# First expert stage over token rows sorted by expert in DRAM, 23 units of 512 rows, in place of all experts on all tokens

## The edit

The router's two choices of each token are made in stage a as groups become ready. A running count of the rows of each expert (a product with a triangular matrix of ones) gives every token its place in the region of its expert, and GpSimd scatters the normalised rows to a DRAM tensor by 64 indirect transfers of 128 rows. Each expert's rows are cut into units of 512, at most 23 in all, and VectorE computes which expert and which rows every unit has. In stage b GpSimd copies the weights of a unit's expert to a fixed buffer and gathers its rows; TensorE transposes them, makes the 12 products, and transposes the result back, which is stored to DRAM. Stage c gathers the two results of each token by 64 indirect transfers, multiplies them by their shares and adds them to the residual; the normalisation for stage c and its first keys, queries and values now come after the last unit. Weights of stage d are loaded and split in stage b instead of in stage a, and the first normalisation of stage a moves from GpSimd to VectorE.

```diff
+K = 2
+UNIT = GT
+NUNIT = NB * P * K // UNIT + E - 1
+REGION = NB * P + P
...
+        ROUTED = ((0, 1), (2, 3), (4, 5), (6,), (7,))
...
+            def scatter(g):
+                for t in range(g * TG, (g + 1) * TG):
+                    for k in range(K):
+                        q.indirect_dma_start(
+                            out=x_units, out_offset=bass.IndirectOffsetOnAxis(ap=x_rows[:, k, t:t + 1], axis=0),
+                            in_=xn_all[:, g, t % TG, :].bitcast(I32), in_offset=None).then_inc(s_scattered, 16)
...
+            q.wait_ge(r_tables, PAD)
+            q.indirect_dma_start(out=x_units, out_offset=bass.IndirectOffsetOnAxis(ap=pad_rows[0:32, 0:1], axis=0),
+                                 in_=pad_zero[:].bitcast(I32), in_offset=None).then_inc(s_scattered, 16)
...
+            def prefix(w):
+                k, c = routed_with(w)
+                if not c:
+                    return
+                n = len(c) * TG
+                pe.wait_ge(r_both, k + 1)
+                if k:
+                    pe.wait_ge(r_rows, k)
+                o = PRE[:, 320:320 + (n + 1) * E]
+                pe.matmul(o, tri_bf[:], both[:, 2 * TG - n:, :], start=True, stop=False, skip_group_check=True)
+                for i in range(n):
+                    ins = pe.matmul(PRE[:, 320 + (i + 1) * E:320 + (n + 1) * E], ones_bf[:],
+                                    both[:, 2 * TG - n + i, :].unsqueeze(1).broadcast_to([P, n - i, E]), start=False,
+                                    stop=(i == n - 1), skip_group_check=True)
+                ins.then_inc(r_at, 1)
...
+            def choose(k, c):
+                n = len(c) * TG
+                tiles = slice(c[0] * TG, c[0] * TG + n)
+                pick, tmp, rest = (ru[x][:, 0:n, :] for x in ("pick", "tmp", "rest"))
+                rankb = rank[:].unsqueeze(1).broadcast_to([P, n, E])
+                best = rc[:, 0:n]
+                def wide(t):
+                    return t.unsqueeze(2).broadcast_to([P, n, E])
+                for j, values in enumerate((logits[:, tiles, :], rest)):
+                    link(v.tensor_reduce(rm[:, j, tiles], values, AX.X, ALU.max))
+                    link(v.tensor_tensor(pick, values, wide(rm[:, j, tiles]), ALU.is_ge))
+                    link(v.tensor_tensor(tmp, pick, rankb, ALU.mult))
+                    link(v.tensor_reduce(best, tmp, AX.X, ALU.max))
+                    mine = chosen[:, j, tiles, :].bitcast(F32)
+                    link(v.tensor_tensor(mine, tmp, wide(best), ALU.is_equal))
+                    if j == 0:
+                        link(v.scalar_tensor_tensor(out=rest, in0=mine, scalar=TAKEN, in1=values, op0=ALU.mult,
+                                                    op1=ALU.add))
...
+            def place(k, c):
+                n = len(c) * TG
+                tiles = slice(c[0] * TG, c[0] * TG + n)
+                v.wait_ge(r_at, k + 1)
+                at = PRE[:, 320:320 + (n + 1) * E].rearrange("p (t e) -> p t e", e=E)
+                link(v.tensor_tensor(spread_at[:, 0:n, :], at[:, 0:n, :],
+                                     base_now[:].unsqueeze(1).broadcast_to([P, n, E]), ALU.add))
+                link(v.tensor_tensor(base_now[:], base_now[:], at[:, n, :], ALU.add))
+                for j in range(K):
+                    ins = v.tensor_tensor(at_[:, j, 0:n, :], chosen[:, j, tiles, :].bitcast(F32), spread_at[:, 0:n, :],
+                                          ALU.mult)
+                link(ins)
+                link(v.tensor_reduce(place_of[:, :, tiles], at_[:, :, 0:n, :], AX.X, ALU.add))
+                v.tensor_copy(x_rows[:, :, tiles], place_of[:, :, tiles]).then_inc(r_rows, 1)
...
+            def unit_table():
+                v.wait_ge(s_split, NG)
+                tt, bc3 = v.tensor_tensor, [P, NUNIT, E]
...
+                tt(unit_rows[:], tr["a"][:], tr["b"][:], ALU.min)
+                link(tt(tu["a"][:], tu["is"][:], per_expert(const("experts")), ALU.mult))
+                link(v.tensor_reduce(tr["b"][:], tu["a"][:], AX.X, ALU.add))
+                v.tensor_copy(unit_expert[:], tr["b"][:]).then_inc(r_tables, 1)
+                link(tt(t3.rearrange("p (u k) e -> p u k e", k=3), tu["is"][:].unsqueeze(2).broadcast_to([P, NUNIT, 3, E]),
+                        bias_in[:].unsqueeze(1).broadcast_to([P, NUNIT, 3, E]), ALU.mult))
+                v.tensor_reduce(unit_bias[:].rearrange("p u k -> p (u k)"), t3, AX.X, ALU.add).then_inc(r_tables, 1)
...
+            def token_rows():
+                v.tensor_tensor(re_[:], rm[:, 1, :], rm[:, 0, :], ALU.subtract).then_inc(r_diff, 1)
+                link(v.scalar_tensor_tensor(out=tb["delta"][:], in0=tb["from"][:], scalar=float(UNIT), in1=const("base"),
+                                            op0=ALU.mult, op1=ALU.subtract))
+                link(v.tensor_tensor(t64, chosen[:].bitcast(F32).rearrange("p k t e -> p (k t) e"),
+                                     tb["delta"][:].unsqueeze(1).broadcast_to([P, K * NB, E]), ALU.mult))
+                link(v.tensor_reduce(t65[:], t64, AX.X, ALU.add))
+                v.tensor_tensor(y_rows[:].rearrange("p k t -> p (k t)"), t65[:],
+                                place_of[:].rearrange("p k t -> p (k t)"), ALU.add).then_inc(r_tables, 1)
+                v.wait_ge(r_exp, 1)
+                link(v.tensor_scalar(rm[:, 0, :], re_[:], 1.0, None, ALU.add))
+                link(v.reciprocal(rm[:, 1, :], rm[:, 0, :]))
+                link(v.tensor_tensor(re_[:], re_[:], rm[:, 1, :], ALU.mult))
+                v.tensor_scalar(share[:, 1, :], re_[:], tg[:, 2:3], None, ALU.mult)
+                v.tensor_scalar(share[:, 0, :], rm[:, 1, :], tg[:, 2:3], None, ALU.mult).then_inc(r_tables, 1)
...
+                if u and routed_with(u)[1]:
+                    if u.c == 1:
+                        v.wait_ge(lg0.lg_copied, 1)
+                    v.wait_ge(lg0.lg_copied, u.c + 1)
+                    choose(*routed_with(u))
+            unrolled(step, 5, 4)
+            unit_table()
+            token_rows()
...
+        def hidden_buf(t, u):
+            k = 2 + 2 * (u % 3)
+            return t[:, k:k + 2, :]
+        def unit_w(u):
+            k = u % 4
+            return w_all[:, :, ROOM + k * EXPERT:ROOM + (k + 1) * EXPERT] if k < 2 else b_w[:, k - 2]
...
+            for u in range(NUNIT):
+                sp.wait_ge(b_yo_done, u + 1)
+                sp.dma_start(y_units[u * UNIT:(u + 1) * UNIT, :].rearrange("(p q) d -> p (q d)", q=TG),
+                             b_yo[:, u % 2, :]).then_inc(b_stored[u % 2], 16)
+                if u % 2 == 0 and u // 2 + 3 < NG:
+                    stage_weights(u // 2 + 3)
...
+        def pool_b(q):
+            blocks = x_units.rearrange("(r q) d -> r (q d)", q=TG)
+            def rows(u):
+                if u >= 3:
+                    q.wait_ge(b_xt, u - 2)
+                q.indirect_dma_start(out=b_x[:, u % 3, :].bitcast(I32), out_offset=None, in_=blocks,
+                                     in_offset=bass.IndirectOffsetOnAxis(ap=unit_rows[:, u:u + 1], axis=0)).then_inc(b_in[u % 3], 16)
+            def weights_of(u):
+                e = q.value_load(unit_expert[0:1, u:u + 1], min_val=0, max_val=E - 1)
+                if u >= 4:
+                    q.wait_ge(b_used, u - 3)
+                q.tensor_copy(unit_w(u), w_all[:, :, bass.ds(e * EXPERT + W12, EXPERT)]).then_inc(b_w_in, 1)
+            q.wait_ge(r_tables, UNITS)
+            q.wait_ge(s_split, NG)
+            weights_of(0)
+            weights_of(1)
+            q.wait_ge(r_tables, LATER)
+            q.wait_ge(s_scattered, 16 * (2 * NB + 1))
+            for u in range(3):
+                rows(u)
+            weights_of(2)
+            weights_of(3)
+            for u in range(3, NUNIT):
+                rows(u)
+                if u + 1 < NUNIT:
+                    weights_of(u + 1)
+                if u == 5:
+                    c_prepare["pool"](q)
+                if u % 2 == 0 and u < 4 + 2 * NG:
+                    i = u // 2 - 2
+                    cols = slice(DW0 + i * DPIECE, DW0 + (i + 1) * DPIECE)
+                    q.wait_ge(s_split_hi, NG + i + 1)
+                    q.tensor_tensor(w_lo[:, cols], stage_d[:, i % 2, :], w_hi[:, cols].bitcast(F32),
+                                    ALU.subtract).then_inc(s_split, 1)
...
+            def turn_in(u):
+                pe.wait_ge(b_in[u % 3], 16 * (u // 3 + 1))
+                if u >= 1:
+                    pe.wait_ge(b_xl, u)
+                for t in range(TG):
+                    ins = pe.transpose(XT[:, t * P:(t + 1) * P], b_x[:, u % 3, t * D:(t + 1) * D], ident[:])
+                ins.then_inc(b_xt, 1)
+            def hidden(u):
+                w = unit_w(u)
+                pe.wait_ge(b_xl, u + 1)
+                pe.wait_ge(b_w_in, u + 1)
+                if u >= 2:
+                    pe.wait_ge(b_relu, u - 1)
+                for c in range(HC):
```

(247 more changed lines are left out.)

498 lines of the change are left out of this document (219 added, 279 removed).

## The computation

```python
def _L0_ffn_ref(input, Wg, W1, b1, W2, b2):   # E = 8, D = 128, H = 256, TOP_K = 2
    logits = jnp.einsum('bsd,de->bse', input, Wg)
    probs = jax.nn.softmax(logits, axis=-1)
    top_vals, top_idx = jax.lax.top_k(probs, TOP_K)
    top_vals = top_vals / jnp.sum(top_vals, axis=-1, keepdims=True)
    onehot = jax.nn.one_hot(top_idx, E, dtype=input.dtype)
    mask = jnp.sum(onehot, axis=2)
    scores = jnp.sum(onehot * top_vals[..., None], axis=2)
    xm = input[None] * jnp.moveaxis(mask, -1, 0)[..., None]
    h = jax.nn.relu(jnp.einsum('ebsd,edh->ebsh', xm, W1) + b1[:, None, None, :])
    y = jnp.einsum('ebsh,ehd->ebsd', h, W2) + b2[:, None, None, :]
    return jnp.sum(y * jnp.moveaxis(scores, -1, 0)[..., None], axis=0)

x = x + jnp.tanh(g_xattn[0]) * _L0_xattn_ref(_layernorm(x), ctx_1024, ...)
x = x + jnp.tanh(g_ffn[0]) * _L0_ffn_ref(_layernorm(x), ...)
x = x + jnp.tanh(g_xattn[1]) * _L1_xattn_ref(_layernorm(x), ctx_1024, ctx_1024, mask, ...)
x = x + jnp.tanh(g_ffn[1]) * _L1_ffn_ref(_layernorm(x), ...)
```

## The kernel as it stood

| | |
|---|---|
| time, median of 3 runs | 716.37 us (715.62 to 718.01) |
| the profiled execution: its span | 713.0 us |
| TensorE (PE) busy | 636.3 us, 89%, 4,078 matmuls |
| weight loads (PEld) busy | 499.7 us, 70% |
| VectorE (DVE) busy | 541.7 us, 76% |
| ScalarE (ACT) busy | 428.6 us, 60% |
| GpSimd (POOL) busy | 119.0 us, 17%, 143 instructions |
| the chain of waits, by engine | PE 72%, DVE 15%, ACT 4%, issue 4%, POOL 2%, DMA 1% |
| DMA traffic | 29.38 MB, mean 41 GB/s |

### Profiler output for the unedited kernel

How to read it: one execution, slowest core, us unless ns; L and a number is a source line. 1 busy time by engine, 2 the same in 40 slices (tenths; PEclk the granted TensorE clock), 3 DMA queues, 4 the chain that set the end, 5 groups by cost and what they waited for, 6 DMA issues and landing times.

```text
span 713.0 us, 12515 instructions
## 1 busy us (share of the span) xinstructions
PE 636.3 (89%) x4078; PEld 499.7 (70%) x4078; DVE 541.7 (76%) x1235; ACT 428.6 (60%) x667; POOL 119.0 (17%) x143
## 2 busy tenths in 40 slices
PE   4766876999999999998599999999997799999996
PEld 3655664778778778776477767777765667788884
DVE  1666566889889879877578787787787569988885
ACT  3353331877777777775277776776775265555553
POOL 4756440110000000000500222022022100000000
PEclk9697655999999999999699999999999699999999
DMA  4422000000000000010244223323400000000000
GB/s 157 122 90 83 32 11 0 1 0 1 2 0 0 0 0 0 0 53 29 70 106 129 81 73 106 101 69 87 118 2 1 0 1 8 24 16 15 15 16 29
DMA packets 23708, 29.38 MB, mean 41 GB/s; under 512 B 3313, under 2 KB 17522, under 8 KB 23666
## 3 DMA queue, kind: packets, MB, share of 16 engines
q1 hardware_dynamic: 23666, 28.84, 14.0%
HBM read 19.99 MB, written 8.85 MB: 40 GB/s over the span
## 4 chain that ended last, share of the span: by engine, by line
PE 72%; DVE 15%; ACT 4%; issue 4%; POOL 2%; DMA 1%; SPq 0%; DVEq 0%; POOLq 0%; ACTq 0%
PE psum L414 13%; PE psum L416 13%; PE psum L415 13%; PE psum L1290 5%; PE psum L1305 3%; DVE c_mx L1461 3%; PE psum L1280 2%; DVE c_sm L1467 2%; PE psum L362 2%; PE psum L557 2%; PE psum L1281 2%; PE psum L957 2%; PE psum L1636 2%; PE psum L576 1%; PE psum L1330 1%
## 5 line engine op out<-in xcount | busy, mean ns | idle before, releaser
L414 PE MATMUL psum<-xh,w_hi 128*128 (+1 forms) x248 | 102.6, 414 | 0.4 <-ACT b_hr L1023 0.4
L1402 ACT ACTIVATE c_pt<-psum 77x512 f32<-77x512 f32 x128 | 74.7, 586 | 46.9 <-PE psum L1290 46.9
L415 PE MATMUL psum<-xl,w_hi 128*128 (+1 forms) x248 | 99.1, 400 | 0.0
L416 PE MATMUL psum<-xh,w_lo 128*128 (+1 forms) x248 | 98.9, 399 | 0.0
L1023 ACT ACTIVATE b_hr<-psum,b1s 128x512 f32<-128x512 f32 x128 | 80.8, 685 | 15.6 <-PE psum L416 15.5
L907 DVE TENSOR_TENSOR b_hl<-b_hs,b_hh 128x1024 fp32r<-128x1024 f32 x64 | 78.2, 1221 | 15.5 <-ACT b_hh L901 15.5
L1083 DVE TENSOR_TENSOR b_hs<-b_hr,psum 128x1024 f32<-128x1024 f32 x64 | 77.8, 1215 | 14.6 <-ACT b_hr L1023 13.0
L901 ACT ACTIVATE b_hh<-b_hs 128x1024 fp32r<-128x1024 f32 x64 | 67.9, 1061 | 33.2 <-PE psum L416 33.1
L1290 PE MATMUL psum<-ident,c_pf 128*77 128x128 f32 x512 | 74.8, 283 | 0.3 <-ACT c_pt L1402 0.3
L1290 PEld LDWEIGHTS psum<-ident,c_pf 128*77 128x77 f32 x512 | 58.3, 150 | 14.7 <-issue 10.2
L1461 DVE TENSOR_REDUCE c_mx<-psum 128x8 f32<-128x616 f32 x64 | 50.9, 795 | 18.9 <-PE psum L1281 18.5
(11 more groups left out here) (208 smaller groups left out, 1251.2 us busy)
## 6 DMA issues: line engine op xcount, KB each, us to landing
w_hi<-c_q_spread SPq DMA_DIRECT2D x24, 256.0 KB
stage<-in_weights SPq DMA_DIRECT2D x8, 576.0 KB, 4.0
c_q_spread<-w_hi SPq DMA_DIRECT2D x7, 512.0 KB, 3.1
ctxg<-in_ctxT SPq DMA_DIRECT2D x16, 156.0 KB, 4.3
c_k_spread<-w_lo SPq DMA_DIRECT2D x8, 312.0 KB, 2.2
x_all<-in_x SPq DMA_DIRECT2D x8, 256.0 KB, 2.9
out_dram<-x_all SPq DMA_DIRECT2D x8, 256.0 KB, 2.3
c_kb<-c_k_spread SPq DMA_DIRECT2D x48, 39.0 KB
```

The lines of the kernel that those rows point to most:

```text
L414: pe.matmul(o, wh, h, start=start, stop=False)
L415: pe.matmul(o, wh, l, start=False, stop=False)
L416: return pe.matmul(o, wl, h, start=False, stop=stop)
L1402: a_.activation(pt[:, q % NC4, :], bank[2 + q % 2][0:S2, :], ACT.Copy).then_inc(pt_done, 1)
```

## Expected

The prediction took TensorE alone to set the expert stage's pace before, and GpSimd possibly to lead the units after. Saving 105 us and adding 60 us at the ends and second attention gave 716 - 105 + 60 = 671 us; predicted 668, range 630 to 708.

## Timing with the edit

Change in run time: +21.0%.

| | before | after |
|---|---|---|
| time, median | 716.0 us (715.31 to 718.01) | 866.98 us (864.74 to 868.48) |
| ratio, with its 95% interval | | 1.2099 [1.2073, 1.2125] |
| the profiled execution: its span | 713.0 us | 865.5 us |
| PE / DVE / ACT / POOL busy, us | 636.3 / 541.7 / 428.6 / 119.0 | 569.1 / 491.7 / 340.5 / 330.6 |

What follows compares the result with a forecast made beforehand.

Steps and rivals of the forecast that it cites:

- a unit at 4.2 us: Expert units of stage b: GpSimd may lead with 4 to 4.5 us; 26 periods of 4.2 us make 110 us, 105 us saved.
- The work ahead of the units: Before the units: choosing, counting, the unit table, last scatters, first gather and 64 scatter issues in the attention stage add 30 us.
- some fifty chained VectorE operations: Before the units: choosing, counting and the unit table, chained on VectorE at about 0.4 us each, within the 30 us added.
- The work behind the units: After the units: store, eight gathers, residual, normalisation and query spreading take about 33 us, 23 us more than before.
- 7 in the second attention: Second attention: it takes on normalisation, which adds 7 us.
- the prediction's 10.7 us: Kernel before, between experts and second attention: 10.7 us passed from the last products to the first scores.
- The way to slower that the prediction named: Scatters, units and gathers: each indirect transfer holds GpSimd 2 us, not 1; units over 5 us, about 740 us; slower 0.11.

## Afterwards

### Why the prediction was wrong

The prediction was 668 us (630 to 708; its own terms add up to 671), faster with a chance of 0.87; the kernel took 866.98 us, and 716.0 before. A unit is up to 512 rows of one expert. Point by point:

**The main cause: the order of GpSimd's instructions closes a loop once per unit.** GpSimd copies the weights of a unit into one of four buffers, and for that, from the fifth unit on, waits for the down product of four units earlier. The gather of the same unit's rows, which does not need that product, stands behind the copy in program order. When the product ends, TensorE has nothing left: its next instructions are the transposes of rows that are only now requested. So every such unit takes the whole way in sequence: copy 1.0 us, in eight of the units a split of 2.1 us, gather 4 to 5.6 us to landing, transposes 1.1 us, hidden and down products with the transposes back 4 to 5.4 us. That is 12.9 us a round, or 11.5 us a unit with the first ones, whose rows were gathered ahead. TensorE waited 132 us for rows in these rounds, and 34 us more for the first unit. With nothing changed but that the gather was issued one unit sooner, a unit took 6.2 us and the kernel 748.64 us; two units sooner, 4.5 us and 711.77 us, 155 us less than the changed kernel and 0.6% under the old one (ratio 0.9936 [0.9901, 0.9971]). The gathers themselves landed no faster (median 4.5 us against 4.1 us). The Trainium skill says in "PSUM — Partial Sum Buffer", section "Engine vs sequencer instructions", that GpSimd's queue is strictly first in, first out; the trace agrees, as each gather from the fifth unit on was issued only after the copy ahead of it, which had waited 7.6 to 11.3 us for TensorE.

**The step that failed: a unit at 4.2 us.** The prediction added up the work of each engine for one unit, took the largest sum as the period, and so had 110 us for the units in place of the 215 us of all experts on all tokens. The units took 267.0 us, from the first transposes to the end of the last product: that is 157 of the 199 us by which the forecast was off. What was left out is that a period is also bounded by any chain of waits that returns to its start one unit later.

With the gather two units ahead the period was 4.5 us and the units took 110.6 us. That this is so near the forecast is in part luck. The sums of TensorE, VectorE and ScalarE were right: 3.9, 3.2 and 3.0 us a unit there, against 3.9, 3.2 and 3.3. That of GpSimd, which was to lead with 4 to 4.5 us, was not: it was busy for some 3 us a unit, as its copy of 1,024 columns took 1.04 us and not up to 2.3. And from 211 to 252 us no engine's sum set the pace: a unit took 5.2 us by another chain of waits, in which the store of a finished unit stands on SyncE's queue behind a load of staged weights that waits for GpSimd. What the kernel would take without that second chain stays open.

**TensorE's clock made the loop longer.** In the stretch from 180 to 330 us the granted clock (1.00 is full speed) was 0.73 on average, against 1.00 before: after each wait of 5 to 9 us for rows TensorE ran its first products at 0.43 us, the 1.2 GHz level, and those that followed at 0.23 us, the 2.4 GHz level. With the gather two units ahead the clock was 1.00 from 180 to 270 us. It is an effect of the wait first, and a part of its price after: by estimate from these rows, six products at 0.43 in place of 0.23 us and four transposes at 1.12 in place of 0.65 us add 1.7 us to a unit. The busy time of TensorE's 456 recorded instructions from the first transposes to the last product says nearly the same: 129.4 us here and 88.8 us with the gather two units ahead, 1.8 us a unit. No run held the clock apart from the waits.

**The work ahead of the units: 30 us predicted, 52.5 us measured.** The cause named was right in part. The prediction gave most of it to some fifty chained VectorE operations and took a scatter for 1 us. A scatter of 128 rows holds GpSimd for 1.27 us with the gap behind it, and the 64 make 81 us; the chain of waits is GpSimd scatters almost without a break from 102 to 167 us, while VectorE was done at 150.6 us. Adding 32 scatters that nothing reads moved the start of the units by 38.3 us.

**The work behind the units: 23 us more predicted, 38.7 us measured, and 10.2 us in place of 7 in the second attention.** Before, 9.1 us passed from the end of the last product to the first scores; the prediction's 10.7 us count from the start of the last products. The prediction had counted the eight transfers of the first group of results. But TensorE transposes the second group ahead of the first scores, and waited 18.8 us for GpSimd's normalisation of it, which stands behind 16 transfers of 1.27 us, a clearing of 4.3 us and the adding; eight more transfers and another adding follow before the second attention runs steadily. Leaving out half of the gathers took 20.5 us off, 2.0 us of which had arisen before the end of the last product, where nothing was changed.

**The way to slower that the prediction named**, GpSimd held for 2 us by each indirect transfer, for about 740 us, had the right engine. Its scatters did stretch the first stage and its gathers did delay the second attention, at 1.27 us each. For the units, where most of the time went, its mechanism was wrong: it needed a GpSimd short of time, and GpSimd was busy for 27% of the time from 180 to 330 us. It was not too slow, it was waiting, with work in its queue that could have run.

**The balance.** With the gather two units ahead, the units save 106 us (216.9 us for the products before, 110.6 now) and the two ends and the second attention take back 101: 711.77 us. Even then the saving of nearly two thirds of the expert products is almost wholly spent at the two ends, where GpSimd's train of scatters and gathers is the largest part of the chain of waits.

### What to carry to other kernels

When work moves to a queue that runs in order, write down for each instruction what it waits for, and what stands behind it: a load that could go at once must not stand behind a copy that waits for a buffer. Before taking the busiest engine's sum as a stage's period, look for chains of waits that come back to themselves, and divide their length by the number of units they span; here a way of some 13 us gave 12.9 us a unit when it spanned one unit and 6.7 us when it spanned two. A replacement of dense work by gathers and scatters has to be priced per transfer at both ends of the stage, where nothing else runs beside it.

### What the runs showed of the hardware that was not expected

GpSimd and VectorE held each other up in the units. GpSimd's split of 448 columns took 2.13 us when it began while VectorE subtracted two 1,024-column operands in SBUF, and 1.13 us in the one case where it did not (run with the gather two units ahead; instructions in order of time, GpSimd's first: start, us, instruction):

```profile
190.78 1.04 POOL L1199 CAST w_all<-w_all 128x1024 fp32r x1 [0.69 <-PE psum L433]
191.79 2.12 POOL L1224 TENSOR_TENSOR w_all<-stage_d,w_all 128x448 fp32r<-128x448 f32 x1
...
195.04 1.05 POOL L1199 CAST b_w<-w_all 128x1024 fp32r x1
...
202.46 1.13 POOL L1224 TENSOR_TENSOR w_all<-stage_d,w_all 128x448 fp32r<-128x448 f32 x1
```

and VectorE's beside them:

```profile
191.30 1.59 DVE L1327 TENSOR_TENSOR xl<-b_hr,xh 128x1024 fp32r<-128x1024 f32 x1
...
194.95 2.23 DVE L1327 TENSOR_TENSOR xl<-b_hr,xh 128x1024 fp32r<-128x1024 f32 x1
...
198.96 1.21 DVE L1327 TENSOR_TENSOR xl<-b_hr,xh 128x1024 fp32r<-128x1024 f32 x1
```

VectorE's subtraction took 1.59 us in place of 1.21 us when it began half-way through GpSimd's copy. The issue of a gather took 1.77 us in place of 0.98 us in all ten units of the changed kernel in which it began while that subtraction ran. The Trainium skill states in "SBUF — State Buffer", section "SBUF: two separate sides", that GpSimd and a VectorE operation with two SBUF inputs lock a shared pair of ports when GpSimd's operation reads SBUF, whoever starts first holding it for its whole instruction. The split agrees: begun at 191.79 us, it ended 1.0 us after VectorE's subtraction, which is about its length alone. The order of recorded starts does not always tell who gives way: the subtraction at 194.95 us began 0.09 us ahead of a copy, and yet it took 2.23 us while the copy kept its 1.05 us.
